# A rotated, conditioned transformer layer on one core: a reordered first phase, and the first feed-forward input prepared inside attention

**Profile.** How to read it: one execution, slowest core, us unless ns; L and a number is a source line. 1 busy time by engine, 2 the same in 40 slices (tenths; PEclk the granted TensorE clock), 3 DMA queues, 4 the chain that set the end, 5 groups by cost and what they waited for, 6 DMA issues and landing times.

```text
span 451.4 us, 9952 instructions
## 1 busy us (share of the span) xinstructions
PE 429.7 (95%) x3336; PEld 326.8 (72%) x3336; DVE 346.5 (77%) x961; ACT 353.7 (78%) x608; POOL 281.7 (62%) x233
## 2 busy tenths in 40 slices
PE   6895999999999999999999999999998899999996
PEld 6672667776777777777777767777775678878885
DVE  6996788888988978988888898889996483636352
ACT  5678978999987999988888998989998462718170
POOL 0695268999998479996868797679892601020000
PEclk9997999999999999999999999999999999999999
DMA  8995899999999499999969999999903001010101
GB/s 230 346 385 153 245 333 356 309 359 319 355 307 294 157 301 333 297 357 313 290 201 307 329 307 336 318 311 267 370 8 105 1 0 48 1 46 0 48 1 46
DMA packets 71334, 102.56 MB, mean 227 GB/s; under 512 B 4598, under 2 KB 37878, under 8 KB 71286
## 3 DMA queue, kind: packets, MB, share of 16 engines
q1 hardware_dynamic: 71282, 101.96, 71.6%
q10 hardware_dynamic: 4, 0.00, 0.0%
HBM read 87.26 MB, written 14.68 MB: 226 GB/s over the span
## 4 chain that ended last, share of the span: by engine, by line
PE 76%; DVE 10%; ACT 6%; issue 4%; DMA 2%; SPq 0%; ACTq 0%; DVEq 0%
PE bank_t L961 21%; PE bank_c L972 13%; PE bank_s L946 11%; PE bank_t L1067 6%; PE bank_m L877 4%; PE bank_s L951 3%; PE bank_m L1001 3%; PE bank_c L1083 3%; PE bank_m L1083 2%; PE bank_m L887 2%; PE bank_s L1067 2%; ACT scores L737 2%; DVE scores L1284 1%; PE bank_c L979 1%; PE bank_m L1085 1%
## 5 line engine op out<-in xcount | busy, mean ns | idle before, releaser
L1284 DVE CUSTOM_DVE_ANT_0 scores<-bank_s,ring 128x512 f32<-128x512 f32 x256 | 170.6, 684 | 36.9 <-PE bank_s L946 24.2
L547 POOL TENSOR_TENSOR ring<-ring,mask_add 128x1024 f32<-128x1024 f32 x90 | 193.4, 2149 | 0.0
L737 ACT ACTIVATE scores<-scores,row_low 128x512 f32<-128x512 f32 x256 | 178.0, 724 | 13.2 <-DVE row_low L1284 12.5
L961 PE MATMUL bank_t<-cst,scores 128*128 128x128 f32 x1024 | 154.4, 273 | 1.5 <-ACT scores L737 0.7
L961 PEld LDWEIGHTS bank_t<-cst,scores 128*128 128x128 f32 x1024 | 127.4, 141 | 34.5 <-issue 4.6
L946 PE MATMUL bank_s<-stack_k,stack_q 96*128 96x512 bf16 x256 | 99.2, 388 | 6.0 <-DMA stack_k<-term_rows 5.3
L746 ACT ACTIVATE probs<-bank_t 128x512 f32<-128x512 f32 x160 | 94.9, 593 | 7.0 <-PE bank_t L961 6.6
L1294 DVE COPY probs<-bank_t 128x512 f32<-128x512 f32 x96 | 65.9, 686 | 0.2 <-PE bank_t L961 0.2
L972 PE MATMUL bank_c<-probs,V 128*32 128x256 f32 x1024 | 61.9, 382 | 0.4 <-issue 0.4
L972 PEld LDWEIGHTS bank_c<-probs,V 128*32 128x32 f32 x1024 | 30.2, 109 | 22.1 <-issue 5.2
L816 ACT ACTIVATE g_now<-bank_t,b_col 128x512 f32<-128x512 f32 x24 | 16.5, 691 | 36.6 <-PE bank_t L1067 36.5
(11 more groups left out here) (153 smaller groups left out, 593.1 us busy)
## 6 DMA issues: line engine op xcount, KB each, us to landing
ring<-in_fside_Bx16xSxS SPq DMA_DIRECT2D x128, 512.0 KB, 8.1
stack_q<-term_rows SPq DMA_DIRECT2D x15, 384.0 KB, 5.9
stack_k<-term_rows SPq DMA_DIRECT2D x15, 384.0 KB, 8.6
term_rows<-parts SPq DMA_DIRECT2D x14, 384.0 KB, 5.1
term_rows<-parts SPq DMA_DIRECT2D x14, 256.0 KB, 4.9
term_rows<-parts SPq DMA_DIRECT2D x18, 128.0 KB, 5.0
probs<-in_x SPq DMA_DIRECT2D x4, 512.0 KB, 7.1
w_raw<-in_L_cond_W SPq DMA_DIRECT2D x2, 1024.0 KB, 6.9
```

The source lines that it names most:

```text
L547: pool.tensor_tensor(src, src, mask_add[:, bass.ds(b * NT + q, 2), :], ALU.add).then_inc(masked, 1)
L737: act.activation(scores[:, u % NSC, :], scores[:, u % NSC, :], ACT.Exp, scale=-1.0, bias=row_low[:, u % NSC:u % NSC + 1]).then_inc(exped, 1)
L961: mm = pe.transpose(t_bank(b, u)[:, P * k:P * k + P], scores[:, u % NSC, P * k:P * k + P], ident)
L1284: dve.tensor_tensor_reduce(out=scores[:, u % NSC, :], in0=s_bank(b, u)[:, :], in1=ring[:, slot_of(b, c), u % 4 // 2, u % 2, :], scale=-1.0 ...
```

**Timings so far.**

| what | value |
|---|---|
| time, median of 3 (lowest to highest) | 453.29 us (452.01 to 454.08) |
| profiled execution, its own time | 453.15 us |
| its span in the profile | 451.4 us |
| TensorE (PE) busy | 429.7 us (95%) |
| PE weight loads (PEld) busy | 326.8 us (72%) |
| ScalarE (ACT) busy | 353.7 us (78%) |
| VectorE (DVE) busy | 346.5 us (77%) |
| GpSimd (POOL) busy | 281.7 us (62%) |
| share of the chain that ended last | PE 76%, DVE 10%, ACT 6%, issue 4%, DMA 2% |

**Reference program.**

```python
x = rotate(x, theta, phi)                       # pairs of features, per sequence
emb = silu(sin_emb(timestep)) @ W_ada + b_ada
scale, shift = split(emb)
x = _ln(x) * (1.0 + scale) + shift
q, k, v = x @ Wq + bq, x @ Wk + bk, x @ Wv + bv
scores = einsum('bhqd,bhkd->bhqk', q / sqrt(16), k) + attention_bias    # bias: 4 x 16 x 512 x 512
scores = where(src_mask, -inf, scores)
ctx = softmax(scores) @ v
x = x + (ctx @ Wo + bo)
h = _ln(x) * g2 + beta2
out = x + gelu2(h @ W1 + b1) @ W2 + b2          # gelu2(z) = z * sigmoid(1.702 z)
```

**Modification.** In the first phase the SiLU is computed ahead of the cosines, and ScalarE's table sets are loaded: one for sine and SiLU, then one that serves logarithm and exponential. The reciprocal root is made as exp(-0.5 ln(v)) with one refinement step of three VectorE instructions, in place of a square root and a reciprocal. The conditioning rows of batches 2 and 3 are made early. On VectorE the rotation of batch 1 moves behind the remainders of q and k, which are taken in pairs; the statistics of batches 1 to 3, their roots and the normalisation of batch 1 move into the units of attention of batch 0. Only two of the five bias slots are filled ahead of the q and k stores; the fifth holds the rotation's scratch first. In attention of batch 3 the rows h of batch 0 are normalised (in the space of `V_next`); they are turned behind the last sum, before the last unit's turns. GELU's table is loaded there, and the normalisation of batches 1 to 3 is adapted. The output is stored tile by tile.

```diff
-KEEP_ON = [14, 10, 5, 8]
+KEEP_ON = [8, 4, 5, 8]
+STAT_AT, ROOT_AT, REFINE_AT, HAT_AT = 1, 3, 4, [5, 6, 7, 8]
+STAT_LATE_AT, ROOT_LATE_AT, REFINE_LATE_AT = 10, 15, 17
+EMBED_ORDER = [0, 2, 3, 1]
...
-TURN_AT = [[13, 17], [11, 20], [11, 20]]
+TURN_AT = [[15, 18], [11, 20], [11, 20]]
...
+ROOT2_AT, REFINE2_AT, NORMALISE_AT = 27, 29, [32, 33]
...
+        bank_emb = [bank_s[0], bank_s[0], bank_t[0], bank_t[1]]
...
-        h_now = sb("h_now", [P, NT, D])
...
+        h_now = V_next[:, :, :, :].rearrange("p t h w -> p t (h w)")
...
-        rotation = scores[:, 0:NT, :].rearrange("p c k -> p (c k)").rearrange("p (b t d) -> p b t d", b=2, t=NT)
+        rotation = ring[:, RING - 1, :, :, :].rearrange("p a b k -> p (a b k)").rearrange("p (b t d) -> p b t d", b=2, t=NT)
...
-            load_mask(0, 1, 0)
...
             for b in range(1, B):
...
+            load_mask(0, 1, 0)
...
-            for c in range(RING):
+            for c in range(2):
...
                 store_half(sp, side, 0, stored_first)
             stack(sp, 0, 0, first=True)
+            load_bias(0, 2, first=True)
             for side in range(2):
                 store_half(sp, side, 1, stored[0])
+            load_bias(0, 3, first=True)
             stack(sp, 0, 1, first=True)
             store_parts(sp, 0, 1)
+            sp.wait_ge(pool_rotated, 2)
+            load_bias(0, 4, first=True)
...
             with sp.Fori(0, B) as b:
-                for i in range(2):
-                    sp.wait_ge(o_done, b * NT + 2 * i + 2)
-                    dst = out[bass.ds(b, 1), HALF * i:HALF * i + HALF, :].rearrange("o (q p) d -> p (o q) d", p=P)
-                    sp.dma_start(dst, o_sb[:, 2 * i:2 * i + 2, :]).then_inc(out_in[i], 16)
-            for i in range(2):
-                sp.wait_ge(out_in[i], 16 * B)
+                for t in range(NT):
+                    sp.wait_ge(o_done, b * NT + t + 1)
+                    dst = out[bass.ds(b, 1), P * t:P * t + P, :].rearrange("o p d -> p (o d)")
+                    sp.dma_start(dst, o_sb[:, t, :]).then_inc(out_in[t], 16)
+            for t in range(NT):
+                sp.wait_ge(out_in[t], 16 * B)
...
+            pool.wait_ge(w_split, 3)
             for b in range(2, B):
...
                 for i in range(4):
                     turn_sine(b, i)
-            pool.wait_ge(w_split, 3)
...
-            pool.wait_ge(rest2, NT)
             for b in range(2, B):
...
             for src, at in ((theta, B), (phi, 2 * B)):
...
+            act.preload_act_table_set("silu_and_others")
             act.wait_ge(angle_step, 10)
...
                                 for v in (x_raw, X))
...
-            def deviations(lo, hi):
+            def root(dst, variance, n):
+                act.activation(dst, variance, ACT.Ln, bias=eps[:, 0:1]).then_inc(log_done, 1)
+                act.wait_ge(log_done, n)
+                act.activation(dst, dst, ACT.Exp, scale=-0.5).then_inc(sd_done, 1)
...
+            def deviations(lo, hi, n):
                 act.wait_ge(aggr_done, hi)
-                act.activation(sd[:, lo:hi], meanvar[:, lo:hi, 1], ACT.Sqrt, bias=eps[:, 0:1]).then_inc(sd_done, 1)
+                root(sd[:, lo:hi], meanvar[:, lo:hi, 1], n)
...
             act.wait_ge(sin_done, 1)
+            act.activation(emb[:, :], sincos[:, SIN_E:COS_E + B], ACT.Silu).then_inc(silu_done, 1)
             cosines(0)
-            act.activation(emb[:, :], sincos[:, SIN_E:COS_E + B], ACT.Silu).then_inc(silu_done, 1)
-            act.wait_ge(ready, 1)
-            act.activation(sd2[:, 0:1], eps[:, :], ACT.Sqrt)
-            deviations(0, NT)
+            act.preload_act_table_set("natural_log_exp_and_others")
...
+            act.wait_ge(ready, 1)
+            deviations(0, NT, 1)
+            cosines(1)
             masks(0, 0, NT)
...
-            cosines(1)
             for c in range(NC):
                 round_first(c, pair[c])
-            act.wait_ge(wscaled, 1)
-            cast_first(0, SIDES[0], 0, bank_e[0], first=True)
-            for n, m in enumerate(SIDES):
-                if n + 1 < NT:
-                    cast_first(n + 1, SIDES[n + 1], 0, bank_e[n + 1], first=True)
-                cast_second(n, m)
             for b in range(2, B):
                 cosines(b)
+            act.wait_ge(wscaled, 1)
+            for pair_of in range(2):
+                for n in (2 * pair_of, 2 * pair_of + 1):
+                    cast_first(n, SIDES[n], 0, bank_e[n], first=True)
+                for n in (2 * pair_of, 2 * pair_of + 1):
+                    cast_second(n, SIDES[n])
             for t in range(NT, TILES, NT):
                 masks(1, t, t + NT)
-            deviations(NT, TILES)
...
+            def deviations2(lo, hi, n):
+                act.wait_ge(aggr_done, TILES + hi)
+                root(sd2[:, lo:hi], meanvar2[:, lo:hi, 1], n)
             def hat(i):
-                if i == NT:
-                    act.wait_ge(shift_col, 1)
+                if i % NT == 0:
+                    act.wait_ge(shift_col, 1 if i < 2 * NT else 2)
...
-            for i in range(NT, 2 * NT):
-                hat(i)
...
                 for u in range(UNITS):
                     exp(b, u)
+                    if first and u == ACT_LAG:
+                        act.wait_ge(sin_part, 8)
...
                     elif of is not None and not first:
...
+                    if first and u == ROOT_AT:
+                        deviations(NT, 2 * NT, 2)
+                    if first and u == ROOT_LATE_AT:
+                        deviations(2 * NT, TILES, 3)
+                    if first and u in HAT_AT:
+                        hat(NT + HAT_AT.index(u))
+                    if last and u == ROOT2_AT:
+                        deviations2(0, TILES - NT, 4)
                     if b + 2 < B and u in HAT2_AT:
...
             for b in range(B):
                 batch(b, b == 0, b == B - 1)
-            def deviations2(lo, hi):
-                act.wait_ge(aggr_done, TILES + hi)
-                act.activation(sd2[:, lo:hi], meanvar2[:, lo:hi, 1], ACT.Sqrt, bias=eps[:, 0:1]).then_inc(sd_done, 1)
...
-            def copy_hT(b, first=False):
+            def copy_hT(b):
                 for c in range(NC):
                     act.wait_ge(h_turned, b * NC + c + 1)
-                    if not first:
-                        act.wait_ge(hT_split, b * NC)
+                    act.wait_ge(hT_split, b * NC)
...
             copy_probs(B - 1, UNITS - 3)
-            deviations2(0, TILES - NT)
             copy_probs(B - 1, UNITS - 1)
+            act.preload_act_table(ACT.Gelu_apprx_sigmoid)
...
-            copy_hT(0, first=True)
             act.wait_ge(w2_in, 16)
...
-            deviations2(TILES - NT, TILES)
             feed(0, first=True)
+            act.preload_act_table_set("natural_log_exp_and_others")
+            deviations2(TILES - NT, TILES, 5)
+            act.preload_act_table(ACT.Gelu_apprx_sigmoid)
             with act.Fori(1, B - 1) as b:
...
                 for _ in range(times):
-                    pe.matmul(bank_t[1][:, 0:P], ident, ident, start=True, stop=True)
+                    pe.matmul(bank_t[2][:, 0:P], ident, ident, start=True, stop=True)
...
             def embed(b):
                 for c in range(NC):
-                    mm = pe.matmul(bank_e[b][:, :], emb_wide[:, c * B + b, :], w_ada_sb[:, c, :],
+                    mm = pe.matmul(bank_emb[b][:, :], emb_wide[:, c * B + b, :], w_ada_sb[:, c, :],
...
             embed(0)
+            pe.wait_ge(angle_step, 10)
+            embed(2)
+            embed(3)
             keep_on(KEEP_ON[1])
...
                 project_side(m, bank_e[n])
             pe.wait_ge(w_split, 3)
+            pe.wait_ge(row_done, 6)
             for h in range(NV):
                 project_v(h, bank_t[h])
-            for b in range(1, B):
-                pe.wait_ge(qk_out, b + 1)
-                embed(b)
+            pe.wait_ge(qk_out, 1)
+            embed(1)
             pe.wait_ge(qk_out, NT)
...
             turn(B - 1, UNITS - 2)
+            ctx_turn(B - 1, HALVES - 2)
+            pe.wait_ge(summed, B * UNITS + FREE_S)
+            turn_h(0, first=True)
             turn(B - 1, UNITS - 1)
-            ctx_turn(B - 1, HALVES - 2)
             back_turn(B - 1, 0)
             pv(B - 1, HALVES - 1)
-            turn_h(0, first=True)
+            project_out(B - 1, 0)
             ctx_turn(B - 1, HALVES - 1)
-            project_out(B - 1, 0)
             pe.wait_ge(w1_split, NC)
...
-            def statistics(b):
+            def statistics(b, tiles=range(NT)):
                 if b < 2:
...
-                for i in range(NT * b, NT * b + NT):
+                for i in (NT * b + t for t in tiles):
...
-                for i in range(NT * b, NT * b + NT):
+                for i in (NT * b + t for t in tiles):
...
-            sines(0)
...
+            sines(0)
             statistics(0)
             def row_scales(b):
-                src = bank_e[b]
```

(109 more changed lines are left out.)

**Predicted.** TensorE was taken as the bound between attention's two ends, where it waits and the change acts. From 453.3 us: -4.5 first phase, +2.5 inserted work, -4.7 seam, -0.3 end, giving 446.3 us, range 441.5 to 450.5.

**Outcome.** Run time went up by 1.8%.

The changed kernel takes 461.53 us (median of 4 executions, 457.73 to 463.24) against 452.76 us beside it. The ratio of the mean times is 1.018, with a 95% interval of 1.0129 to 1.0232, so it is slower, by between 1.3% and 2.3%; the forecast was 446.3 us. Here and in the experiments, executions over 1.5% above the fastest of the same kernel belong to a second, slower state and are left out of medians and ratios.

What follows compares the result with a forecast made beforehand.

Steps and rivals of the forecast that it cites:

- The charge for the work inserted into attention: Attention of batches 0 and 3: inserted instructions cost 2 us in batch 0, ScalarE having under 2 us of slack, 0.5 in batch 3.
- The first phase: Before attention: about 3 us of earlier stores, plus stores landing 1.5 us faster behind four bias transfers; 4.5 us gained.
- the later root and its refinement against the table loads saved ahead of it: First phase: removed table loads gain little, since three refinement steps and the later root use up what they free.
- The passage from attention to feed-forward: Seam: feed-forward starts about 3 us sooner, the 1.43 us GELU wait and a few tenths more vanish; 4.7 us gained.
- the end: Very end of the kernel: storing the output tile by tile saves perhaps 0.3 us.
- The way to a slower kernel that the prediction named as strongest: Attention of batch 0: late GpSimd rotation and scaling delay masked bias; 10 us lost, 454 us. Slower by over 0.5%: 0.06.

**Why the prediction was wrong.**

The main cause: VectorE instructions that take two inputs from SBUF, and `tensor_scalar` from SBUF to SBUF, stand still while GpSimd adds the mask, 2.13 us at a time, and the change put such instructions into attention, whose work is cut into 64 units per batch. The three instructions of a reciprocal root's refinement and four normalisations in batch 3 lasted 7.63 us in place of 1.96, and eleven units there lost 8.37 us; with six of GpSimd's additions left out in that stretch they lost 1.23 us and the kernel took 454.9 us in place of 461.53. The same at unit 17 of batch 0: 4.12 us lost, 1.28 us with three additions left out. That kernel took 455.1 us, but only 2.84 us of the 6.0 us between the two profiles are this stall; unit 16 came sooner as well, and batch 3 lost 1.0 us less. Seven such instructions, added to the kernel before and nothing else of its work changed, cost 6.1 us (453.4 to 459.5 us); seven of about the same length, `bn_stats` and `bn_aggr`, cost 0.2 us. A sign of it was in the kernel before already: in its feed-forward a `tensor_tensor` with both inputs in SBUF took 1.56 us beside a GpSimd addition, where the median of 32 was 0.69 us.

Point by point:

- The charge for the work inserted into attention was the step that failed. It was 2 us for batch 0 and 0.5 us for batch 3, by the instructions' own lengths against ScalarE's idle time in one stretch. Batch 0 lost 8.85 us, batch 3 lost 8.37 us: 17.2 us where 2.5 were charged. Of these, 10.0 us went away where GpSimd's additions were left out (7.14 in batch 3, 2.84 at unit 17), and 2.5 us stayed there as the price of the inserted work itself. The lengths were right for an idle GpSimd (0.17 us for 12 elements, 0.35 to 0.41 us for 128x256) and wrong beside it (up to 2.00 and 2.22 us in the changed kernel). VectorE works in the order of its program, so the next sum, and with it the exponential and TensorE's turns, waited as long. The Trainium skill, page "SBUF — State Buffer", section "Who interferes with whom", says that a VectorE instruction with two SBUF inputs, or one in a two-port mode, and a GpSimd instruction that reads SBUF block each other for the whole instruction, and that one with a single SBUF input outside those modes does not. The traces agree in both parts: 2.00 us for 12 elements with two inputs, 0.37 us for a `bn_stats` beside an addition.
- TensorE's clock probably added to it. TensorE waited 1.59 and 2.17 us in batch 3, and its clock then was at 0.57 of full speed over 318 to 322 and 325 to 329 us; without GpSimd's additions it stayed at 1.00. In the three kernels that kept the changed kernel's instructions in batch 3 and had no low clock there, the loss was 0.7 us less than the duration of the seven instructions (3.57 against 4.29 us, for one); here it was 0.7 us more. That these 1.5 us are the clock's was not shown by itself.
- The first phase was forecast to gain 4.5 us and gained 2.85. What was named did happen and more: from the first turn of x to the first sum it took 18.55 us in place of 24.76, since the rotation and statistics had left the chain and the stores landed in 2.31 us, not 5.40. But the first turn came at 17.71 us in place of 14.35. The prediction set the later root and its refinement against the table loads saved ahead of it, as if they were even; they weren't. ScalarE's root stood behind the rounding of the weights, which waited 4.59 us for a DMA. Putting this order and the mask's load back did not bring the first sum forward (36.55 us): then the first conditioning matmuls were late behind their own DMA, and behind them the first turn, at 18.36 us, stood until TensorE had made the conditioning rows of batches 2 and 3, whose eight matmuls the change had put ahead of it (12.95 to 17.63 us). Why the early transfers come later was not settled; between 6 and 14 us the DMA moved 233 and 255 GB/s in the changed kernel, 271 and 341 before.
- A late bias load was not in the prediction's sum. The fifth slot held the rotation's scratch, and its load was issued at 51.92 us; unit 16 waited for the mask addition behind it. With the load issued earlier, unit 16's sum came 3.1 us sooner and the kernel took 456.2 us, though part of that is again fewer meetings with an addition (batch 3 lost 3.23 us). The rest of what units 0 to 16 lose (4.4 us together), where ScalarE's normalisations and VectorE's statistics of three batches lie, was not taken apart.
- The passage from attention to feed-forward was forecast well: 4.7 us and 0.3 us for the end, measured 4.16 us in all. Feed-forward starts 8.03 us after the last sum in place of 10.49, and the wait for GELU is gone.
- The way to a slower kernel that the prediction named as strongest was GpSimd starting later, so that masked bias comes late. Masked bias was late once, at unit 16, by the order of the loads. But GpSimd cost most by being busy beside VectorE, and of this the prediction had nothing.

The 2.85 and 4.16 us gained at the two ends and the 17.2 us lost between them give the 10.1 us of the two profiles. That the changed kernel's times spread over 5.5 us (457.73 to 463.24) fits the cause, as how many of the instructions meet an addition depends on a few tenths of a us; with one profile per kernel it is not shown. With two orders of the first phase put back the kernel took 455.6 us though its first sum came no sooner: both pairs of normalisations missed the additions in the profile, and batch 3 lost 3.57 us. Most of that gain is luck of timing and not a repair.

**What to carry to other kernels.**

Before moving VectorE work into a loop, look at its operands and at GpSimd's row in the same stretch: beside a busy GpSimd, an instruction with two SBUF inputs, or a `tensor_scalar` from SBUF to SBUF, costs up to one GpSimd instruction, however few its elements. Put such work where GpSimd waits. The forms that kept their length here were `bn_stats`, `bn_aggr` and a sum with one of its two inputs in PSUM; moving the work to ScalarE was not tried. And check a moved chain at its new front: an instruction put behind a wait for a DMA takes that wait with it, and other work put ahead of it on the same engine delays it as well.

**What the runs showed of the hardware that was not expected.**

- A VectorE instruction of 12 elements with two SBUF inputs took 0.17 us alone and up to 2.20 us beside a GpSimd addition of 2.13 us; it ended within 0.05 us of the addition's end. `bn_stats` (0.37 us), `bn_aggr` (0.10 us), and the sum of a PSUM bank with the ring (0.69 us) took the same beside GpSimd's mask additions as alone.
- GpSimd's mask additions stayed at 2.11 to 2.20 us in all kernels, whoever waited: the one that had begun ran on.
- VectorE got its turn in the gap between two additions, about 0.1 us long: of three refinements in a row, one slipped through in 0.17 us in the changed kernel. It began 0.04 us ahead of the next addition; in two other kernels instructions that began 0.04 to 0.05 us ahead of one took 2.19 and 2.20 us. An instruction that began in the last 0.2 us of an addition kept its length.
